# Another set of step numbers for a software-pipelined attention and feed-forward block

### What does this kernel compute?

```python
# x: 8 sequences x 512 tokens x 256 channels; 16 heads, BD = HS = 16, a window of 64 past tokens
disp = x @ W_disp.T; val = x @ W_val.T                    # per head
strain = disp_win - disp[:, :, :, None, :]                # (B, NH, T, 64, BD)
fused = strain @ strain_fused_w.T + strain_fused_b
bond_logits = (gelu(bond_feats + pos_feat) @ bond_out_w.T)[..., 0]
damage = sigmoid((gelu(damage_feats) @ damage_out_w.T)[..., 0] + damage_out_b)
logits = where(cmask, bond_logits - damage * 10.0, -inf)
out = einsum('bhtw,bhtwd->bhtd', softmax(logits), val_win) @ c_proj_w.T
x = layernorm(x + out)
h = gelu(x @ ternary(W1).T + b1)                          # 256 -> 1024
x = layernorm(x + h @ ternary(W2).T + b2)                 # ternary: sign by half the mean of |w|
```

### Which lines change?

Only step numbers change, nearly all of them by one to nine steps. No instruction is added or taken away, but for 5 instead of 8 filler matmuls in `keep_warm`. The four entries of a tuple are the four blocks (sixteen: the rounds); in a tuple of tuples the outer index is the group of heads or the part.

```diff
-TURN_AT = (2, 2, 2, 2, 2, 2, 2, 2, 2, 2, 2, 2, 2, 2, 2, 2)
+TURN_AT = (3, 2, 1, 2, 2, 3, 2, 2, 2, 3, 2, 2, 2, 2, 3, 3)
 TANH_AT = (3, 3, 3, 3, 3, 3, 3, 3, 3, 3, 3, 3, 3, 3, 3, 7)
-COMBINE_AT = (4, 4, 4, 4, 4, 4, 4, 4, 4, 4, 4, 4, 4, 4, 4, 5)
-MASK_AT = (4, 4, 4, 4)
+COMBINE_AT = (4, 4, 3, 4, 5, 4, 4, 5, 3, 4, 3, 4, 3, 4, 4, 5)
+MASK_AT = (8, 5, 3, 4)
-MAX_AT = (5, 6, 6, 7)
-SUB_AT = (4, 6, 5, 20)
-EXP_AT = (7, 9, 8, 8)
-BAND_AT = ((12, 11, 11), (13, 12, 13), (14, 14, 14), (15, 15, 14))
-COPY_AT = ((13, 13, 14), (14, 14, 14), (15, 15, 15), (16, 16, 17))
-WEIGH_AT = ((14, 14, 14), (16, 15, 14), (17, 17, 16), (17, 17, 16))
-LAST_BAND_AT = (21, 21, 21, 21)
-LAST_COPY_AT = (20, 14, 26, 16)
+MAX_AT = (5, 6, 6, 9)
+SUB_AT = (4, 6, 5, 19)
+EXP_AT = (7, 10, 8, 7)
+BAND_AT = ((12, 11, 12), (13, 12, 13), (14, 14, 14), (15, 15, 14))
+COPY_AT = ((13, 13, 13), (14, 14, 13), (15, 15, 13), (16, 16, 15))
+WEIGH_AT = ((14, 14, 14), (16, 15, 14), (16, 17, 16), (17, 17, 16))
+LAST_BAND_AT = (20, 21, 21, 21)
+LAST_COPY_AT = (27, 16, 28, 18)
...
-ATTN_AT = (18, 18, 20, 32)
-TURN_ATTN_AT = (19, 18, 17, 25)
+ATTN_AT = (18, 18, 19, 30)
+TURN_ATTN_AT = (19, 18, 17, 26)
-RESIDUAL_AT = (20, 19, 17, 2)
-PROJECT_AT = (20, 19, 17, 28)
-STATS_AT = (21, 20, 26, 32)
-RSTD_AT = (21, 20, 26, 32)
-NORM_AT = (22, 21, 27, 33)
-TOKENS_AT = (24, 21, 20, 30)
-TOKENS_OUT_AT = (23, 22, 31, 34)
-HIDDEN_BIAS_AT = ((25, 23, 20, 23), (25, 23, 21, 22))
-HIDDEN_AT = ((25, 23, 30, 32), (25, 23, 30, 33), (26, 23, 30, 38), (26, 24, 31, 38))
-GELU_AT = ((26, 25, 28, 26), (27, 27, 28, 40))
-FEED_BIAS_AT = (26, 25, 31, 26)
-FEED_AT = ((26, 26, 35, 39), (26, 27, 37, 39))
-FEED_STATS_AT = (27, 28, 37, 34)
-FEED_RSTD_AT = (27, 28, 37, 34)
-RESULT_AT = (29, 29, 46, 40)
+RESIDUAL_AT = (20, 18, 17, 3)
+PROJECT_AT = (21, 18, 17, 28)
+STATS_AT = (21, 20, 29, 32)
+RSTD_AT = (21, 20, 35, 28)
+NORM_AT = (22, 21, 31, 32)
+TOKENS_AT = (24, 22, 22, 29)
+TOKENS_OUT_AT = (22, 22, 31, 35)
+HIDDEN_BIAS_AT = ((24, 23, 23, 22), (26, 23, 24, 22))
+HIDDEN_AT = ((25, 23, 30, 31), (25, 23, 30, 32), (26, 23, 31, 32), (26, 25, 31, 37))
+GELU_AT = ((26, 25, 27, 31), (27, 27, 27, 37))
+FEED_BIAS_AT = (26, 26, 33, 26)
+FEED_AT = ((26, 26, 34, 37), (26, 27, 37, 37))
+FEED_STATS_AT = (27, 27, 36, 35)
+FEED_RSTD_AT = (27, 28, 36, 39)
+RESULT_AT = (30, 27, 44, 36)
-FILL_AT = {28: 8}
-DISP_AT = {1: 1, 2: 6, 3: 10}
-FEAT_AT = {0: 1, 1: 2, 2: 9, 3: 13}
+FILL_AT = {28: 5}
+DISP_AT = {1: 0, 2: 6, 3: 10}
+FEAT_AT = {0: 1, 1: 2, 2: 9, 3: 14}
-VALUES_AT = (17, 19, 20, 23)
-ABS_AT = (1, 2, 3, 5)
-TOTAL_AT = 5
-TERN_AT = (10, 15, 16, 18, 20, 24, 25, 28, 31, 32, 33, 40)
+VALUES_AT = (15, 19, 21, 24)
+ABS_AT = (1, 2, 4, 6)
+TOTAL_AT = 8
+TERN_AT = (10, 15, 17, 18, 21, 24, 25, 29, 30, 32, 33, 41)
```

### Where does the old version spend its time?

The page is one execution under the profiler, slowest core; times in us unless marked ns, Lnnn a source line. Parts: engine busy times, 40 slices in busy tenths (PEclk is TensorE's granted clock), DMA queues, the critical chain, the costliest instruction groups (busy, mean ns, idle before and its releaser), DMA issues.

```text
span 203.5 us, 3695 instructions; the slowest of 8 cores (200.3 to 203.5 us)
## 1 busy us (share of the span) xinstructions
PE 159.9 (79%) x1320; PEld 89.9 (44%) x1320; DVE 146.6 (72%) x218; ACT 150.2 (74%) x121; POOL 145.4 (71%) x105
## 2 busy tenths in 40 slices
PE   7929596977765197795997879986969985988891
PEld 7816243322221022342345634432726544976790
DVE  3499889299999969999799089999942595033302
ACT  2269999949895999997899996999899932511020
POOL 6779999599977999999889779996996103010101
PEclk9975969696999669998599999999999999999999
DMA  5899729504999773000002570000046302460000
GB/s 120 202 311 357 195 64 172 80 0 108 191 196 189 150 187 70 2 3 0 3 0 65 118 141 30 3 2 2 12 73 178 77 3 52 81 177 29 0 0 26
DMA packets 16930, 18.66 MB, mean 92 GB/s; under 512 B 1584, under 2 KB 14096, under 8 KB 16912
## 3 DMA queue, kind: packets, MB, share of 16 engines
q1 hardware_dynamic: 16272, 17.85, 38.9%
q10 hardware_dynamic: 640, 0.57, 1.1%
HBM read 12.42 MB, written 5.51 MB: 88 GB/s over the span
## 4 chain that ended last, share of the span: by engine, by line
PE 29%; issue 25%; DVE 22%; POOL 10%; ACT 7%; DMA 4%; DVEq 1%; POOLq 1%; ACTq 0%
DVE ring L672 12%; PE lg_ps L942 11%; POOL ring L604 7%; DMA band<-band_scratch 3%; PE sum_ps L1090 3%; DVE lt_ps L664 2%; PE now_ps L891 2%; PE lt_ps L1108 2%; DVE now_ps L694 2%; ACT ring L448 2%; POOL E_ L615 2%; PE sum_ps L1034 1%; PE turn_ps L965 1%; DMA band_scratch<-E_ 1%; DVE pt_sb L749 1%
## 5 line engine op out<-in xcount | busy, mean ns | idle before, releaser
L604 POOL TENSOR_TENSOR ring<-past,now 128x896 f32<-128x896 f32 (+7 forms) x64 | 125.1, 1992 | 4.4 <-DMA past<-features 2.3
L448 ACT ACTIVATE ring<-ring,posb 128x2048 f32<-128x2048 f32 (+7 forms) x64 | 117.1, 1892 | 1.7 <-POOL ring L604 1.6
L672 DVE TENSOR_TENSOR ring<-past,now_ps 128x1152 f32<-128x1152 f32 (+7 forms) x64 | 80.2, 1274 | 6.7 <-DMA now<-features 3.8
L942 PE MATMUL lg_ps<-ring,small 128*32 128x512 f32 (+14 forms) x512 | 68.2, 640 | 13.8 <-ACT ring L448 10.1
L619 POOL TENSOR_TENSOR rstd<-ve,minus_half 128x1 f32<-128x1 f32 x8 | 4.4, 552 | 44.2 <-DVE ve L778 44.2
L942 PEld LDWEIGHTS lg_ps<-ring,small 128*32 128x32 f32 x512 | 13.1, 117 | 40.6 <-ACT ring L448 17.7
L471 ACT ACTIVATE th<-lt_ps,half_bias 128x256 f32<-128x256 f32 x16 | 7.4, 465 | 11.7 <-DVE lt_ps L664 11.7
L1090 PE MATMUL sum_ps<-w,hT 128*128 128x256 f32 x48 | 11.4, 384 | 0.3 <-ACT hT L491 0.3
L664 DVE STREAM_TRANSPOSE lt_ps<-lg_ps 128x512 f32<-128x512 f32 x16 | 11.5, 722 | 0.0
L615 POOL TENSOR_TENSOR E_<-logit,mx 128x1024 f32<-128x1024 f32 (+1 forms) x4 | 7.6, 1899 | 4.5 <-DVE mx L721 4.5
L1090 PEld LDWEIGHTS sum_ps<-w,hT 128*128 128x128 f32 x48 | 8.7, 190 | 2.6 <-ACT hT L491 1.6
(11 more groups left out here) (156 smaller groups left out, 215.4 us busy)
## 6 DMA issues: line engine op xcount, KB each, us to landing
band<-band_scratch SPq DMA_DIRECT2D x16, 256.0 KB, 4.6
band_scratch<-E_ SPq DMA_DIRECT2D x4, 512.0 KB, 10.7
past<-features SPq DMA_DIRECT2D x4, 512.0 KB, 10.4
band_scratch<-E_ SPq DMA_DIRECT2D x28, 64.0 KB, 3.6
w<-w1T SPq DMA_DIRECT2D x1, 1024.0 KB, 8.7
w<-w2T SPq DMA_DIRECT2D x1, 1024.0 KB, 12.1
past<-features SPq DMA_DIRECT2D x4, 256.0 KB, 6.7
now<-features SPq DMA_DIRECT2D x4, 224.0 KB, 10.8
```

Source lines behind the costliest of these rows:

```text
L448: nc.scalar.activation(v, v, ACT.Gelu, bias=posb[:, u:u + 1]).then_inc(gelu_done, 1)
L604: nc.gpsimd.tensor_tensor(to, before, at, ALU.subtract).then_inc(diff_pool, 1)
L672: nc.vector.tensor_tensor(to, before, at, ALU.subtract).then_inc(diff_dve, 1)
L942: ins = nc.tensor.matmul(lg_ps[r % 2][32 * hg:32 * hg + 32, :].rearrange("p (h t) -> p h t", h=HPG)[:, :, lo:P], wlog[:, s, :], ring[:, g ...
```

### What were the times without the change?

| | |
|---|---|
| median of 3 runs | 205.67 us (204.85 to 206.71) |
| profiled execution, its own time | 205.21 us |
| span of its slowest core (core 7) | 203.5 us |
| TensorE busy | 159.9 us, 79% |
| VectorE busy | 146.6 us, 72% |
| ScalarE busy | 150.2 us, 74% |
| GpSimd busy | 145.4 us, 71% |
| granted TensorE clock, mean of each core | 0.903 to 0.941 |

### Did it help?

The edit cost 1.4% of the run time.

The changed kernel takes 208.37 us (median of 6 runs, 207.77 to 209.77); the kernel before, with its runs beside these counted in, 205.82 us. The ratio is 1.0135, 95% interval 1.0105 to 1.0166: slower by about 2.5 us, outside the predicted range of 200.2 to 206.0 us.

What follows compares the result with a forecast made beforehand. Between about 30 and 160 us no single engine was taken to lead, with VectorE, ScalarE and GpSimd all nearly full. Gains of 1 + 1 + 0.8 = 2.8 us off 205.67 gave 203.0 us, range 200.2 to 206.0.

Steps and rivals of the forecast that it cites:

- all work stays: Whole kernel: the work is unchanged and only each engine's order changes, so the question is which waits go; no size.
- the term for the end: Kernel's end: last subtraction before block 2's reciprocal root, exponential about 1.7 us sooner, bands landing sooner; 0.8 us gained.
- turned and copied earlier: Kernel's end: block 2's bands turned and copied earlier, counted within the 0.8 us gain there; no size of its own.
- The start: Kernel's start: TensorE waits 2.3 us for ternary sizes; about half lies before ring slots others need; 1 us gained.
- The middle: About 30 to 160 us: no single engine leads, so reordering wins only the few idle tenths left; 1 us gained.
- The rival: Five rounds transpose later, tanh unmoved; three stopping ScalarE cost 4 us: 207. No own chance; slower by over 1%: 0.13.

### Why was the prediction wrong?

The forecast was 2.8 us faster; the kernel became 2.5 us slower. The main cause of the measured outcome is TensorE's lower clock at the end, ahead of and over block 2's hidden products, and a smaller part is the new order there. The changed kernel ran block 2's hidden products (L1067) at 1.2 GHz in 5 of 8 cores, 4.4 to 4.8 us for what takes 3.5 at 2.4 GHz; the kernel before did so in 1 core of 8. The three other cores of the changed kernel had 1.2 GHz just ahead of these products. With 7 filler matmuls in the 1.9 us in which TensorE waits in front of them, the changed kernel went from a ratio of 1.0135 to one of 1.0023 (0.9998 to 1.0047), while the same fillers did nothing for the kernel before (1.0008). The step that failed first is "all work stays", read as "it keeps its durations when only its order moves": the sum had no term for the clock. The second is the term for the end, 0.8 us to be gained, in which an earlier band copy was counted as a gain: the stretch from the last gelu to the end grew by 1.6 us.

How much of the 2.5 us is the clock is less sharp than that ratio, for it was taken on another set of runs. Between the two sets the fillers took 1.0 us off the changed kernel's median core (205.0 to 204.05 us) and 1.4 us off its slowest (206.65 to 205.25), out of 2.0 and 2.25 us that these had lost; the measured time is that of the slowest. The mean granted clock went the same way: 0.913 in the changed kernel, 0.919 filled, 0.920 to 0.922 in the kernel before. The fillers did not undo all of it, for six cores of the filled kernel still had 1.2 GHz somewhere between the last gelu and the end, ahead of the hidden products or behind them. What order alone costs at the end is read from cores without it: from the last gelu to the last layernorm's last instruction 37.9 us in the best such core of the filled changed kernel, 37.2 in the best of the kernel before, with or without fillers. That is as much as the maxima are late. How the rest divides is open.

Point by point:

- *The end, 0.8 us to be gained through an earlier last exponential and earlier bands.* The first half of the argument held: with GpSimd's last subtraction ahead of block 2's root, the last exponential starts 2.2 us after the maxima in place of 3.7, a gain of 1.5 us where 1.7 was forecast. It won little, because the maxima themselves came 0.75 us later after the last gelu (6.4 for 5.65 us), and because TensorE, with block 2's feed-forward, was what the end waited for. TensorE's wait for a late band, 0.8 and 0.9 us in two cores of the kernel before, its slowest among them, is gone in all cores of the changed kernel; but it is gone too with GpSimd's root back in its old place, so the bands were not what the end waited for. From the last gelu to the end it takes 39.4 us in place of 37.8.
- *The same term also counted block 2's bands, "turned and copied earlier".* This was counted as a gain and is a loss. The rows show VectorE taking them in the order of its stream: the third band copy, moved from step 63 to 61, waits about 2 us for TensorE's turn of that band, and round 14's transpose, moved from step 62 to 63, now stands behind it. In the median core it went from 3.5 us before the last gelu's end to 1.2 us behind it; the tanh, the partial maximum and round 15's transpose follow. The copies were no sooner for it: block 2's last values were weighed 3.7 us after the last gelu, 3.4 before. With that order alone put back (ratio 1.0079, 1.0049 to 1.0108), the maxima came 0.4 us sooner; the other 0.35 us was not traced to one move.
- *The start, 1 us from TensorE's 2.3 us wait for the ternary sizes.* That wait went away and gave nothing. The size sums are 1.14 us each on ScalarE; one of them only moved from the first four units (7.8 to 6.8 us) to the next four (6.9 to 8.1 us). The wait was TensorE's, and ScalarE was the bound.
- *The middle, 1 us from the few idle tenths.* Waits moved, they did not go: ScalarE waits 0.85 us for round 2's transpose in place of 2.5, and 2.2 for round 3's in place of 0.6. First to last gelu takes 149.5 us, 148.8 before.
- *The rival, 4 us if three of five later transposes stop ScalarE.* The time went its way, but not through its mechanism: ScalarE's waits for transposes are 12.8 us in place of 11.7. Of the five rounds only round 14 waits clearly longer, 1.9 us in the median core for none before, and that behind the band copies and not behind a subtraction.

What stays open is why the clock falls in one order and not in the other. With everything but the end changed, the end has its old order and the same 1.9 us gap on TensorE, and came 0.6 us later; still 7 of 8 cores were at 1.2 GHz over the hidden products, and the kernel took 1.4 us more than the kernel before (ratio 1.0068). So no move at the end is needed for the lower clock there. The gap is in both kernels; when it comes differs, and so does what ran before it. The Trainium skill, "TensorE: Matmul & The Clock Gate", section "Part 1: The HAM clock gate", says that the observation behind the gate runs on its own and is not started anew with the kernel, so that the point of change varies from run to run. This agrees with one gap having two outcomes here; no run moved the gap alone, so it is not shown.

It is open too why the changed kernel with only GpSimd's root put back ahead of the last subtraction was slower still (1.0179 for 1.0135): the two were not timed side by side, and its mean granted clock was the lowest of all, 0.908.

### What carries over to other kernels?

In a schedule that is already tight, price a move by what stands behind it in the same engine's queue: a copy placed earlier makes all behind it wait for its input. When TensorE has a gap of about 2 us ahead of a critical run of matmuls, look at the granted clock of every core and not of the slowest alone, and try fillers in the gap: here they cost nothing where the clock had held, and gave back 1.0 us in the median core and 1.4 us in the slowest where it had not. Then look where the lower clock went, for in six of eight cores it had only moved. A wait that disappears is a gain only if its engine was the bound.

### What did the runs show of the hardware?

GpSimd's subtraction slows down when VectorE does the same kind of work beside it. L615 with 128x512 values takes 1.11 us where GpSimd starts it after VectorE's half is done (the kernel before, where it starts at 170.44 us and VectorE's half ended at 169.19; the kernels that put GpSimd's root back first show the same), and 1.88 to 1.90 us in all eight cores of the changed kernel, where VectorE's L744 runs at the same time. VectorE's takes 1.08 us both times. The exponential behind it felt only 0.2 us of these 0.77, since ScalarE was busy with the first half's exponential for the rest: that is the difference between the 1.7 us forecast and the 1.5 us measured. The Trainium skill, "GPSIMD Engine Reference", section "2. Architecture", says that GpSimd's read and write ports to SBUF are shared with VectorE, and the rows agree, with all of the delay on GpSimd's side.

Filling one gap did not keep a stretch of 1.2 GHz out of the end. In the changed kernel with 7 fillers ahead of the hidden products, four cores had it over the fillers and started these products 1.0 us later. Two others were at 1.2 GHz at about 188 us, which made what follows the first of the last bands' copies 19.0 us long in place of 18.1. Single cores of three other kernels with the changed end show the same; no core of a kernel with the old end had it there. The changed end has 5 fillers there in place of 8; whether that is why was not tried.
